# A 13x13 convolution by nested row differences: twelve row products of a quad become nine

**Profile.** One profiled execution on the slowest core, in us unless ns is written; L12 is line 12 of the kernel. 1 busy time (PEld: TensorE's weight loads), 2 busy tenths in 40 slices (PEclk: granted clock), 3 DMA queues, 4 the chain that ended last, 5 costly groups with the idle time before them and its releaser, 6 DMA issues.

```text
span 372.2 us, 7077 instructions; the slowest of 8 cores (362.5 to 372.2 us)
## 1 busy us (share of the span) xinstructions
PE 301.8 (81%) x2814; PEld 264.6 (71%) x2814; DVE 205.2 (55%) x347; ACT 217.5 (58%) x287; POOL 154.9 (42%) x94
## 2 busy tenths in 40 slices
PE   0020546999879999999998699999669999999991
PEld 0020546999858888988887488999448788889870
DVE  2769999879463555429419568460304414314462
ACT  1045913675594895876862964295559848355352
POOL 0027792771746516696442424417262264000000
PEclk9999988999978999999999789999889999999996
DMA  7999999997172489689989979968923954525646
GB/s 203 238 267 183 215 195 198 222 218 135 35 108 87 109 205 203 149 212 167 246 195 198 239 174 193 227 157 135 130 31 87 225 136 115 135 71 147 171 108 169
DMA packets 51104, 61.79 MB, mean 166 GB/s; under 512 B 5120, under 2 KB 49024, under 8 KB 51072
## 3 DMA queue, kind: packets, MB, share of 16 engines
q1 hardware_dynamic: 49824, 60.04, 76.9%
q10 hardware_dynamic: 1248, 1.31, 1.5%
HBM read 42.45 MB, written 18.87 MB: 165 GB/s over the span
## 4 chain that ended last, share of the span: by engine, by line
PE 35%; DMA 21%; DVE 19%; SPq 11%; issue 6%; ACT 5%; POOL 2%; DVEq 0%; ACTq 0%
PE conv L1091 22%; PE fus L1146 11%; DMA xr<-in_x 10%; DMA z_f<-in_x 6%; DVE w_lo L806 6%; SPq L329 4%; DVE xr L890 3%; SPq L356 3%; DMA rest<-in_x 3%; DMA out<-xr 2%; DVE x_stats L752 2%; SPq L406 2%; SPq L399 1%; ACT z_f L593 1%; ACT xr L642 1%
## 5 line engine op out<-in xcount | busy, mean ns | idle before, releaser
L1091 PE MATMUL conv<-z_hi,w_hi 128*128 128x188 f16 (+1 forms) x864 | 218.6, 253 | 26.6 <-DVE z_lo L519 17.6
L1091 PE MATMUL conv<-z_lo,w_hi 128*128 128x188 f16 (+1 forms) x864 | 218.6, 253 | 0.0
L1091 PE MATMUL conv<-z_hi,w_lo 128*128 128x188 f16 (+1 forms) x864 | 218.4, 253 | 0.0
L1091 PEld LDWEIGHTS conv<-z_hi,w_hi 128*128 128x128 f16 x864 | 87.0, 101 | 35.9 <-DVE z_lo L519 17.6
L1091 PEld LDWEIGHTS conv<-z_lo,w_hi 128*128 128x128 f16 x864 | 86.6, 100 | 13.6 <-issue 13.2
L632 ACT ACTIVATE xr<-fus,bias 128x384 f32<-128x384 f32 x94 | 53.6, 580 | 64.0 <-PE fus L1146 61.9
L1091 PEld LDWEIGHTS conv<-z_hi,w_lo 128*128 128x128 f16 x864 | 86.7, 100 | 0.4
L1146 PE MATMUL fus<-xr,wx 128*128 128x384 f32 x188 | 76.4, 520 | 7.5 <-ACT xr L632 3.8
L519 POOL TENSOR_TENSOR z_lo<-zd,z_hi 128x735 f16<-128x735 f32 x23 | 38.2, 1682 | 63.0 <-ACT z_hi L614 63.0
L642 ACT ACTIVATE xr<-y 32x384 f32<-32x384 f32 x92 | 50.6, 550 | 21.8 <-DVE y L873 20.6
L752 DVE BATCH_NORM_STATS2 x_stats<-xr 96x6 f32<-96x512 f32 x72 | 44.1, 674 | 24.0 <-DMA xr<-in_x 23.9
(11 more groups left out here) (104 smaller groups left out, 185.4 us busy)
## 6 DMA issues: line engine op xcount, KB each, us to landing
xr<-in_x SPq DMA_DIRECT2D x60, 288.0 KB, 9.3
out<-xr SPq DMA_DIRECT2D x48, 288.0 KB, 3.8
z_f<-in_x SPq DMA_DIRECT2D x64, 132.0 KB, 9.7
rest<-in_x SPq DMA_DIRECT2D x48, 96.0 KB, 3.2
out<-xr SPq DMA_DIRECT2D x48, 96.0 KB, 3.6
xr<-in_x SPq DMA_DIRECT2D x6, 384.0 KB, 10.1
att_in<-in_x SPq DMA_DIRECT2D x6, 384.0 KB, 6.2
z_f<-in_x SPq DMA_DIRECT2D x14, 120.0 KB, 7.7
```

What stands on the lines that cost most here:

```text
L1091: ins = nc.tensor.matmul(dst[:, :, n0:n1], w, z[:, par, j, e, p:p + NR, n0 + m:n1 + m], start=(first and i == 0 and n == 0), stop=(last an ...
```

**Timings so far.**

| | before |
|---|---|
| median time | 370.02 us |
| profiled execution | 373.95 us, span 372.2 us on the slowest core |
| PE busy / weight loads busy | 301.8 us / 264.6 us |
| DVE, ACT, POOL busy | 205.2, 217.5, 154.9 us |
| DMA | 61.79 MB, mean 166 GB/s |
| die 0, die 1 (median span, granted clock) | 368.5 us, 0.958; 365.6 us, 0.939 |

**Reference program.**

```python
x = x + conv_preact(group_norm(x, G=32))      # x: (16, 64, 192, 192) float32
# conv_preact(v): F_att, F_idt = v[:, :16], v[:, 16:]
pooled = F_att.mean(axis=(2, 3))
h1 = gelu(pooled @ w1.T + b1)
k = (h1 @ w2.T + b2).reshape(B, 16, 3, 3)     # one depthwise 3x3 kernel per image and channel
out_dk = depthwise_3x3(F_att, k)
out_lk = conv_13x13(F_att, lk_filter)         # 16 -> 16 channels, padding 6
out = concat([out_lk + out_dk, F_idt])
out = einsum('bchw,oc->bohw', out, fusion_w) + fusion_b
```

**Modification.** The row scheme is nested once more: rows are taken in quads, with four single-row groups G0 to G3, their pairs C01, C23, C02, C13, and ALL. A strip has nine row products (B1, B0, B2, A1, A0, A2, C1, C0, C2), each for three column forms (27 in all), of 4 blocks of 96 columns in three float16 matmuls: 324 matmuls a strip in place of 216. Each row product has its own PSUM bank (`conv` has 5), picked by `product_banks`. The raw rows are loaded once, to partitions 0 to 63, and normalised into both column shifts. Input differences take two levels (`ze`, `zd`), and 18 row groups of 147 elements are split into halves, before 15. The weights of more forms are summed and split at the start and once for image 1. VectorE evicts the fused units with bias and residual in one instruction on all partitions (`rest` is cleared on the other 96); ScalarE no longer evicts.

```diff
-PRODUCTS = [(JAB, XS), (JAB, XE), (JAB, XO), (JA, XS), (JB, XS), (JA, XE), (JA, XO), (JB, XE), (JB, XO)]
+G0, G1, G2, G3, C01, C23, C02, C13, ALL = range(9)
+F_AT, H_AT, E_AT, D_AT = 0, NQ, NQ + ZH, NQ + 2 * ZH
+B1, B0, B2, A1, A0, A2, C1, C0, C2 = range(9)
+PRODUCTS = {B1: (ALL, D_AT, 1), B0: (C02, H_AT, 2), B2: (C13, H_AT + 1, 2),
+            A1: (C01, E_AT, 2), A0: (G0, F_AT, 4), A2: (G1, F_AT + 1, 4),
+            C1: (C23, E_AT + 1, 2), C0: (G2, F_AT + 2, 4), C2: (G3, F_AT + 3, 4)}
...
-                eng.wait_ge(z_diff, s)
-            for ix in columns:
-                for h, (i0, n) in enumerate(rows_of(t)):
...
+                eng.wait_ge(z_cols, s - 1)
+            for h, (i0, n) in enumerate(rows_of(t)):
...
+            engine.tensor_tensor(ze[:, :, :, :], zx[:, 0:ZE, :, :], zx[:, 2:2 + ZE, :, :], ALU.subtract).then_inc(z_even, 1)
+            quads = zx[:, 0:NQ, :, :].rearrange("p (a i) e n -> p a i (e n)", a=NA)
+            later = zx[:, 1:1 + NQ, :, :].rearrange("p (a i) e n -> p a i (e n)", a=NA)
+            engine.tensor_tensor(zd[:, NQ:NQ + ZH, :, :].rearrange("p (a i) e n -> p a i (e n)", a=NA),
+                                 quads[:, :, 2:4, :], later[:, :, 2:4, :], ALU.subtract)
+            eng.wait_ge(z_even, s + 1)
+            engine.tensor_tensor(zd[:, 0:NQ, :, :], ze[:, 0:NQ, :, :], ze[:, 1:1 + NQ, :, :], ALU.subtract).then_inc(z_diff, 1)
...
+                low_part(nc.gpsimd, pool, s, 2).then_inc(zx_free, 1)
+                low_part(nc.gpsimd, pool, s, 1)
+                low_part(nc.gpsimd, pool, s, 0).then_inc(z_ready, 1)
...
+                dve.wait_ge(fuse_done, g + 1)
...
+                nc.vector.scalar_tensor_tensor(out=xr[:, load_of(i) % R, cols], in0=fused(g), scalar=bias[:, image:image + 1],
+                                               in1=rest[:, i % 2, cols], op0=ALU.add, op1=ALU.add).then_inc(out_ready, 1)
...
+                v, row, step = PRODUCTS[k]
                 par = s % 2
...
+                for e in range(3):
+                    dst = product(s, k)[:, e, :].rearrange("p (a n) -> p a n", a=NA)
+                    for m in some:
...
+                        for n, (w, z) in enumerate(((hi, z_hi), (hi, z_lo), (lo, z_hi))):
+                            ins = nc.tensor.matmul(dst[:, :, n0:n1], w, z[:, par, row:row + (NA - 1) * step + 1:step, e, n0 + m:n1 + m],
```

More of the change, by code:

```diff
@@ L49 @@
 S = B * T
-NP = NR * NW
-ZR = NR + 1
-ZI = 2 * ZR + 1
+NA = NQ // 4
+NP = NA * NW
+ZI = NQ + 3
+ZE, ZH = NQ + 1, NQ // 2
+ZROWS = NQ + ZH + ZH + NA
 ZC = 4 * MW
@@ L105, in product_order, with product_done, posted, product_banks @@
 def product_order(s):
[L106 to L116, removed]
+    return list(range(NK)) if s else [A0, C2, B1, B0, B2, A1, A2, C1, C0]
+def product_done(s, k):
+    return NK * s + 1 + product_order(s).index(k)
+def posted(s, k):
+    return POSTS * s + k
+def product_banks():
+    free_at, bank = [-1] * CONV_BANKS, {}
+    for s in range(S):
+        order = product_order(s)
+        for k in order:
+            n = free_at.index(min(free_at))
+            bank[s, k] = n
+            behind = [k] if k == B1 else range(B0, k + 1)
+            free_at[n] = NK * s + max(order.index(i) for i in behind)
+    return bank
+BANK = product_banks()
+SPARE = min(range(CONV_BANKS), key=lambda n: max(k for k in range(NK) if BANK[S - 1, k] == n))
+assert max(k for k in range(NK) if BANK[S - 1, k] == SPARE) <= A2
+_USES = [(s, k) for s in range(S) for k in product_order(s)]
+BEFORE = {use: next((u for u in _USES[:i][::-1] if BANK[u] == BANK[use]), None) for i, use in enumerate(_USES)}
+MIDS = ((ALL,), (C02, C13), (C01, C23), (G1, G2))
+STATIC = ((G0, G3), (G0, G3), (C02, C13), (ALL,), (C01, C23), (G1, G2))
+def mids_at(v):
+    return next(i for i, group in enumerate(MIDS) if v in group)
 def fusions(s):
@@ L145, in load_of, with half_of @@
     return LOADS.index((i // TILES, i % TILES, False))
+def half_of(s, u):
+    return u // TA if s < S - 1 else u % TA // 2
 def load_count(n):
@@ L190, in build @@
[L190 to L193, removed]
-        rest = sb("rest", [128, 2, PIX])
+        ef = edge[:, 0:12 * 256].rearrange("p (b e n) -> p b e n", b=4, e=3)
+        ec_rows = edge[:, 12 * 256:18 * 256].rearrange("p (b e n) -> p b e n", b=2, e=3)
+        rest = sb("rest", [128, 2, PIX])
+        spare = rest[:, :, :].rearrange("p s n -> p (s n)")
@@ L300, in build @@
         post = sem("post")
+        columns = sem("columns")
         placed = sem("placed")
@@ L343, in rows_of, with load_raw @@
             return [(lo[h], hi[h] - lo[h]) for h in range(2)]
-        def load_raw(eng, s, columns=range(PW)):
+        def load_raw(eng, s):
             image, t = divmod(s, T)
             if s >= 2:
-                eng.wait_ge(z_diff, s)
-            for ix in columns:
-                for h, (i0, n) in enumerate(rows_of(t)):
[L352 to L357, removed]
+                eng.wait_ge(z_cols, s - 1)
+            for h, (i0, n) in enumerate(rows_of(t)):
+                p0 = NQ * t - 1 + i0 - (1 - h)
+                for l in range(2):
+                    at = 32 * h + 16 * l
+                    eng.dma_start(z_f[at:at + 16, s % 2, i0:i0 + n, 2:2 + W],
+                                  raw_v[image, 1 - h, l, 0:ATT, p0:p0 + n, :]).then_inc(raw_loaded[s % 2], 16)
         def bank_of(g):
@@ L415, in store, with load_base @@
                     store_part(sp, i, part, k, ch)
+            def load_base(image):
+                if image:
+                    sp.wait_ge(mids_low, len(MIDS))
+                for i in range(2):
+                    sp.dma_start(wf[:, 1 + i, 0:3:2, :],
+                                 wbase[:, (12 + 2 * i) * 256:(14 + 2 * i) * 256].rearrange("p (e n) -> p e n", e=2)).then_inc(base_loaded, 16)
             for k in range(CHUNKS):
                 load_chunk(sp, 0, k)
[L419 to L427, removed]
+            load_raw(sp, 0)
+            for i in range(2):
+                sp.dma_start(wf[:, 3 * i, 0:3:2, :], wbase[:, 2 * i * 256:(2 * i + 2) * 256].rearrange("p (e n) -> p e n", e=2)).then_inc(mid_loaded, 16)
+            for i in range(2):
+                sp.dma_start(ef[:, :, 2 * i, :],
+                             wbase[:, 4 * 256:12 * 256].rearrange("p (b e n) -> p b e n", b=4, e=2)[:, :, i, :]).then_inc(edge_loaded, 16)
+            load_base(0)
             load_raw(sp, 1)
@@ L468, in _ @@
                 sp.wait_ge(out_ready, units_until(i))
[L469 to L473, removed]
+                for part, k, ch in idt_parts + att_parts:
                     store_part(sp, i, part, k, ch)
@@ L505, in normalise_jobs, with part_of, part_count, low_part @@
             i0, i1 = max(a0, b0), min(a0 + an, b0 + bn)
[L506 to L520, removed]
+            yield 0, 64, i0, i1
+            for h, (r0, n) in enumerate(rows_of(t)):
+                if r0 < i0:
+                    yield 32 * h, 32 * h + 32, r0, i0
+                if r0 + n > i1:
+                    yield 32 * h, 32 * h + 32, i1, r0 + n
+        def part_of(n, s):
+            at, rows_ = ((F_AT, NQ + ZH), (E_AT, ZH), (D_AT, NA))[n]
+            src = (zd[:, :, :, :], ze[:, 1:ZE:2, :, :], zx[:, 3:NQ:4, :, :])[n]
+            return src, at, at + rows_
+        def part_count(n, s):
+            return 3 * s + 1 + (n if s == 0 else 2 - n)
+        def low_part(engine, eng, s, n):
+            eng.wait_ge(z_high, part_count(n, s))
+            src, a, b = part_of(n, s)
+            return engine.tensor_tensor(z_lo[:, s % 2, a:b, :, :], src, z_hi[:, s % 2, a:b, :, :], ALU.subtract)
         @block.gpsimd
@@ new lines, in _ @@
+            pool.wait_ge(edge_sums, 3)
+            nc.gpsimd.tensor_tensor(ec_pairs[:, 2, :, :], ec_rows[:, 0, :, :], ec_rows[:, 1, :, :], ALU.add).then_inc(edge_sums, 1)
+            pool.wait_ge(mags_max, 1)
+            nc.gpsimd.tensor_tensor(ec_pairs[:, 0:2, :, :], ef[:, 0:4:2, :, :], ef[:, 1:4:2, :, :], ALU.add).then_inc(edge_sums, 1)
+            low_part(nc.gpsimd, pool, 0, 1)
+            low_part(nc.gpsimd, pool, 0, 2).then_inc(zx_free, 1)
+            mids_taps(0)
+            mids_rows(0)
@@ L565, in _ @@
+            mids_pairs(0)
             for s in range(1, S):
                 if s > 1:
-                    differences(nc.gpsimd, pool, s)
-                split_low(nc.gpsimd, pool, s)
+                    column_differences(nc.gpsimd, pool, s)
+                    row_differences(nc.gpsimd, pool, s)
                 if s == T - 1:
-                    mids_of(1)
+                    mids_taps(1)
+                if s == T:
+                    mids_rows(1)
+                if s == 1:
+                    pool.wait_ge(z_diff, 2)
+                low_part(nc.gpsimd, pool, s, 2).then_inc(zx_free, 1)
+                low_part(nc.gpsimd, pool, s, 1)
+                low_part(nc.gpsimd, pool, s, 0).then_inc(z_ready, 1)
+                if s == 1:
+                    pool.wait_ge(static_low, len(STATIC))
```

(143 more changed lines are left out.)

434 lines of the change are left out of this document (205 added, 229 removed).

**After the run.** The edit cost 15.8% of the run time.

The changed kernel takes 430.56 us (median of 4 runs, 427.94 to 431.91) where the kernel before takes 371.03 us beside it: ratio 1.158, 95% interval 1.152 to 1.164. The forecast was 350 us, range 334 to 374. The kernel is 59 us slower, and its matmuls still follow each other as fast as forecast.

A forecast was written before the change was run, and what follows sets the result against it. The prediction took TensorE to set the pace past the start, with the DMA engines behind it. From 370 us it took 9 (middle) and 14 (last strips), added 10 (start), took 7 (first three strips): 350 us, range 334 to 374.

The forecast's parts named there:

- a strip takes 3.5 us less: TensorE past the start: a strip's matmuls and fused units fall from 23.4 to 19.9 us, 3.5 us less.
- 44 to 46 ns: TensorE in each strip: one 96-column matmul takes this long if the 4 ns stay and weight loads stay hidden.
- the 23.4 and 19.9 us of the sum: TensorE time a strip: 18.1 + 5.3 = 23.4 us before, 14.6 + 5.3 = 19.9 us after.
- the term in doubt: TensorE's weight load, one per matmul: whether it stays hidden at 96 columns; 45 ns was expected to be reachable.
- the rival built on it: Weight load costs 53 ns or more before each matmul, strip saves under 1 us, longer start: 376 us; slower given 0.19.
- GpSimd was put at 15.6 us a strip: GpSimd in each strip: elements grow from 4753 to 6811 at 2.3 ns each, 15.6 us, just under the new pace.
- The start was put at 10 us more: VectorE at the start: half as many weights again to split and four row differences for two, 10 us added.
- The middle was to gain 9 us: Five strips of the middle: only half of TensorE's gain counted, 9 us less.
- the prediction halved the gain here: Middle strips: DMA engines already full from 155 to 180 us, so only half of the gain counts, -9 us.
- The last strips were to gain 14 us: Four strips behind the middle: the whole of TensorE's gain counted, 14 us less.
- evens out: Strips: ScalarE loses the evictions, VectorE gains them and loses the residual add; no net time counted.

**Why the prediction was wrong.**

**The main cause.** The changed kernel is 59 us slower (430.6 us for 371.0) because its other engines bring the strips to TensorE later, at the start and in the order of their queues. Its matmuls are as fast as forecast. About 20 us are queue order: with the chunk loads on SyncE, and the normalising and odd columns on ScalarE, put back to the places of the kernel before, it takes 410.9 us. Of the 40 us that are left, 24 stand at strip 1 already in that run: the first row product of strip 1, which ScalarE copies once, comes at 106.4 us for 82.4. A delay of 20 us put into the start of the kernel before made that kernel 20.2 us slower (95% interval 16 to 23), so a late start is paid to the end. The last 16 us are those of strips 1 to 8, less what the last strips win, and only part of their cause is shown.

**Where TensorE is the limit, a strip takes 3.5 us less: right at full clock.** A matmul of 96 columns was put at 44 to 46 ns with its weight load hidden; 36 of them take 1.57 us, 43.6 ns each. Where TensorE does not stop, the first products of strips 9, 10 and 11 of the changed kernel come 23.5 and 22.9 us apart, for 26.2 and 25.0 before: 2.7 and 2.1 us less, at a granted clock of 0.95 and 0.96 for 1.00. With the queue places put back and the clock at 1.00 they come 22.4 and 21.6 us apart, 3.8 and 3.4 us less. In length the strips are some 2 to 3 us over the 23.4 and 19.9 us of the sum, before and after. This was the term in doubt, and the rival built on it (a load of 53 ns or more before each matmul, 376 us) did not come about. The Trainium skill, TensorE: Matmul & The Clock Gate, section Back-to-back issue gap, puts a sustained stream of load and matmul pairs at about 81 ns for 128 columns. The trace does not agree, with 43.6 ns at 96 columns and a load before each matmul. As an estimate from the page's figure, 324 matmuls at 81 ns would take 26 us a strip, more than the 18.1 us of the 216 before.

**GpSimd was put at 15.6 us a strip, under TensorE's pace: right.** By the mean times of its instructions a strip takes it 16.2 us.

**The start was put at 10 us more: mis-sized, 24 us and more.** The prediction counted weights and row differences by their number. Up to the first product of strip 1 VectorE is busy 87.5 us in the changed kernel, and 82.9 us with the queue places put back, for 66.9 in the kernel before: 16 of the 24 us are busy time, 8 are more idle time. The splitting of weights grew by only 4 us (26.4 for 22.0 us). The row differences that VectorE takes are 7.4 us for 2.7. The rest is in what was counted as small: the second column difference of strips 0 and 1 takes 4.22 us each time for 539 elements, its neighbour of the same size 1.1 to 1.4 us, and the rest of the first normalisation 7.2 us for 2.9. The next weights then wait for sums on GpSimd and for ScalarE's rounding (5.9 us of VectorE's idle time). Nine row products also pass through five PSUM banks in turn, and TensorE stood 16.3 us until the first product of strip 0 was copied. With that copy and two additions put ahead, and two of four early statistics tiles behind strip 0, the kernel took 407.4 us for 410.9, and a wait of 12.7 us for weights took the place of the old one. So the time of the start is in the preparation of weights and input; that is read from busy times and waits, and no run shows what each part of it costs.

VectorE in the changed kernel (timeline; line 611 on GpSimd runs 4.14 us from 71.58):

```profile
71.35 1.12 DVE L541 TENSOR_TENSOR zx<-z_f,zx 128x539 f32<-128x539 f32 x1
72.39 4.22 DVE L542 TENSOR_TENSOR zx<-z_f,zx 128x539 f32<-128x539 f32 x1
76.65 1.54 DVE L547 TENSOR_TENSOR ze<-zx 128x1323 f32<-128x1323 f32 x1
```

**The queues were not priced at all: the step that was missed.** The prediction read the diff for work added and removed, and took the same order for granted. The diff puts two waits further forward in in-order queues. SyncE's chunk loads wait 48.3 us for VectorE's statistics of strip 2 with the raw load of strip 5 behind them, and the DMA share is 0.01 from 120 to 150 us. ScalarE normalises a strip further ahead and sooner, and waits 91.1 us in all for raw rows, for 9.1 before, with the rounding of the next strip behind. Put into the kernel before, these two moves alone make it 433.1 us. Neither can be judged by itself: in the changed kernel the chunk loads put back give 425.6 us, and with ScalarE's normalising put at product 1 as well it is 430.8 us again. There it stands ahead of a square root on whose result TensorE then waits, 20.3 us in all. With the normalising at product 3 and the odd columns at product 5 that wait is 4.1 us and the kernel takes 410.9 us.

**The middle was to gain 9 us: wrong.** With the queue places put back, the kernel is 24.0 us late at the first product of strip 1 and 48.7 us at that of strip 8, so it loses another 25 us there. From strip 1 to strip 8 (length, then PE, PEld, DVE, ACT and POOL busy, clock, DMA share, GB/s; the kernel before, then the changed one with the queue places put back):

```profile
82.40:260.75 178.35, 169.22 (x1654) 150.59 (x1651) 98.93 (x176) 119.30 (x159) 89.20 (x55) 0.96 0.80 167
```

```profile
106.40:309.50 203.10, 159.24 (x2503) 137.23 (x2500) 143.63 (x237) 100.11 (x120) 125.32 (x63) 0.88 0.64 135
```

TensorE stands idle 44 us there, for 9 before, and is busy only 10 us less, where seven strips at 3.5 us would be 24.5. So, as an estimate, 35 us go to waits and some 14 of the forecast gain to the lower clock (0.88 for 0.96). The longest waits that the profile names there are those for VectorE's evictions, 24.3 us in 7; before, no eviction was on TensorE's list there. Why VectorE evicts late is not shown, and the evictions alone are not the cause: with ScalarE evicting instead, TensorE waits 9.0 us for evictions and 19.2 us for ScalarE's placing of the results, where the placing was 7.5 us. VectorE's added work has a part in it: it is 285 us busy for 205 over the whole kernel, and idle work of 59 us added to the strips of the kernel before made that 11 us slower (7 to 13). The rest is open. The DMA engines, by which the prediction halved the gain here, were not the limit: their share is 0.64 over these strips, for 0.80 before.

**The last strips were to gain 14 us: right in kind.** With the queue places put back the kernel is 48.7 us late at strip 8 and 37.9 us at strip 11, so these three strips win 10.8 us on the kernel before, 3.6 us each.

**That VectorE takes over ScalarE's evictions evens out, the prediction said.** It is better than that: with ScalarE evicting and VectorE adding the residual again, the kernel with its old queue places takes 419.2 us for 410.9.

**What to carry to other kernels.**

A faster engine is worth its saving only in stretches where it never waits, so price a change by the chain that feeds it, and the start first: a delay there went to the end nearly one to one (20.8 us of work, 20.2 us of time). Read a diff for what moves in each in-order queue as well as for what is added: a load placed ahead of another waits with everything behind it. And undo an order exactly: the same instructions two and four products earlier cost 20 us.

**What the hardware showed that I had not expected.**

A weight load per matmul is hidden even at 96 columns: 43.6 ns a pair, where the load's record alone is 0.10 us.

VectorE instructions with two SBUF inputs stretch while GpSimd works. An instruction on 96x1 elements takes 0.16 us, and right after it another one of that size 2.20 us, over a GpSimd instruction of 2.53 us that began at 144.51:

```profile
144.48 0.16 DVE L828 TENSOR_TENSOR newt<-newt,x_var 96x1 f32<-96x1 f32 x1
...
144.85 2.20 DVE L830 TENSOR_TENSOR x_rstd<-x_rstd,newt 96x1 f32<-96x1 f32 x1
```

That instruction is one of a chain that TensorE waits for. The Trainium skill, SBUF — State Buffer, where it tells of the shared port pair, has VectorE, in an instruction with two SBUF inputs, and GpSimd take it by an exclusive lock for a whole instruction, the other one blocking. The trace agrees, as VectorE's instruction ends with GpSimd's, at 147.05 us. The 4.22 us of the column difference above fit it too: GpSimd's instruction ends at 75.72 us, VectorE's at 76.61.
